# Vision tower, two layers on eight cores: token means by one-column matmuls, score products summed directly behind q/k, values behind them, the two softmaxes mixed without a reciprocal, transfers reordered

## The chip, the cores and the metric

The kernel runs on the eight cores of one Trainium2 chip, each with two of the sixteen images. Nothing is exchanged between the cores. The time is the device time of the slowest core in microseconds (us); a profiled execution also gives each core's span, from its first to its last instruction, which is some 2 us shorter. TensorE (PE; its weight loads are PEld), VectorE (DVE), ScalarE (ACT), GpSimd (POOL) and SyncE (SP) each work through a queue of their own in order and wait for each other by semaphores.

## The reference, cut to what matters

Each image becomes 38 tokens of 256 features: a class row, a second class row and 36 patch rows.

```python
h = tok(x)                                          # patches @ W + b, class rows, positions
h = h + attn0(layernorm(h))                         # differential attention, below
h = h + ffn0(layernorm(h));  h = h + attn1(layernorm(h));  h = h + moe(layernorm(h))

# attn0: heads are the axis that attends, at each token by itself
scores = einsum('bsnd,bsmd->bsnm', q, k) / HEAD_DIM ** 0.25     # 8 x 8 heads, depth 16, twice
attn1, attn2 = softmax(scores1) @ v, softmax(scores2) @ v
a = attn1 - lam * attn2
a = a * rsqrt(mean(a * a) + EPS) * ln_w + ln_b
return (a * (1 - LAMBDA_INIT)) @ Wo
```

The root mean square makes `a` free of any factor that is common to a row of heads, as long as the epsilon takes the same factor squared.

## The kernel before, in words

A core holds its 2 x 38 = 76 tokens in 76 partitions. All is float32 unless marked. Each engine's program is written out by hand in one function per engine; the order in the text is the order on the engine, and there is no scheduler. `wait(name)` is a semaphore wait on an event that another engine (or, for steps that depend on each other, the same engine) raises; `step` waits for the instruction just issued.

**Token stage.** `embed_sb` holds patches and patch weights in six chunks of 128 rows and comes in three transfers; TensorE sums six products and one for class, bias and positions (`rows_sel_sb`, L339) into PSUM. VectorE takes statistics from there (L775, L776), subtracts the mean into `hc0` in two halves (L779), and TensorE turns these (L347, with the identity out of `const_sb`). ScalarE copies them to `hc0T`.

**q, k, v.** `wqkv_sb` comes in three transfers: q and k of the first attention, of the second, and the values. TensorE multiplies all three in that order (L356). Nothing is normalised here: the reciprocal deviation `rstd0`, by POOL, enters as the scale of the exponentials.

**Scores.** For the first attention sixteen products `prod0[d]` of a q and a k dimension, four by VectorE (L801) and twelve by POOL (L1057, in three instructions of four), are summed by TensorE with the identity as stationary operand (L377). The second attention's scores are a product and a sum on VectorE alone (L806, L808). VectorE takes both maxima (L813), subtracts (L814), ScalarE takes both exponentials at once (L666), VectorE sums them (L816), forms `mix0 = -lambda * sum0 / sum1` (L817, L818) and the mixture `amix = p0 + mix0 * p1` (L820, L821). That is the mixture times `sum0`, and the epsilon gets `sum0` squared (L831, L832).

**Values.** `prodv[m]` is the values of head m times the mixture's column, m = 0 to 4 by VectorE (L827), 5 to 7 by POOL (L1067). TensorE turns and sums them (L403, "terms"); ScalarE squares and copies (L673, L674), TensorE sums the squares by head (L411).

**Beside it.** ScalarE's queue between the q/k copies and the exponentials: copy of the values (L661), wait for `w0_sb`, centre the output weights `wo0` (L641 twice, L644 twice). TensorE's queue has, between the sums and the terms, `wob` (L386, eight issues of one column, waits for the centred `wo0`) and a mean (L314). POOL's queue: wait for `const_sb`, casts and masks (L1038 to L1046), the power for `rstd0` (L1025), the twelve products. `keep_warm(n)` issues n products of 256 bf16 columns whose result is nowhere used; they are called fillers here (L296). A float32 product is two issues on TensorE and stands as two in the trace.

**Transfers.** All large ones are in SP's queue in the order of use; `rows_sel_sb` is issued by ScalarE.

## Time and profile before

| | us |
|---|---|
| time, median of 3 runs | 68.07 (67.84 to 68.19) |
| the profiled execution: time | 68.0 |
| its span, slowest core (6) | 66.2 |
| spans of all cores 0 to 7 | 65.6, 65.0, 65.6, 65.7, 65.5, 66.1, 66.2, 65.6 |
| busy on core 6: PE, DVE, ACT, POOL | 59.5, 31.8, 20.8, 14.8 |

The trace is that of one execution. A matmul's end is modelled, and busy time of TensorE includes the fillers. "[0.59 <-DMA ...]" behind a line is idle time of the engine ahead of it and what ended it. The granted clock of TensorE is shown as a share of 2.4 GHz: 1.00 is that, 0.50 is 1.2 GHz.

### The profile page before, as it was taken

The page shows a single profiled execution, that of the slowest core. Times are in us where ns is not written, and L with a number is a line of the kernel's source. Part 1 is how long each engine was busy: PE and PEld are TensorE (multiplying, and loading weights), DVE is VectorE, ACT ScalarE, POOL GpSimd, SP SyncE. Part 2 cuts the span into 40 slices and gives each one's busy share as a digit, 9 for nine tenths or more (in the row PEclk, how much of TensorE's full clock was granted, in tenths as well). Part 3 has the DMA queues.
Part 4 walks back from the last instruction along what each step waited for, and adds up shares of the span by engine and source line. Part 5 has one row for each costly group of instructions (what it writes and reads, how often), then busy time and mean ns, then how long its engine had stood idle before and what let it go on. Part 6 is the DMA issues. An engine that isn't in the chain of part 4 may idle for free.

```text
span 66.2 us, 1305 instructions; the slowest of 8 cores (65.0 to 66.2 us)
## 1 busy us (share of the span) xinstructions
PE 59.5 (90%) x500; PEld 50.5 (76%) x500; DVE 31.8 (48%) x107; ACT 20.8 (31%) x59; POOL 14.8 (22%) x41
## 2 busy tenths in 40 slices
PE   4997988979999989999999999999999999999700
PEld 3663455649999975887877788999999999999500
DVE  1000009389048915207677889579799711000520
ACT  2400001416639939312412612832430111031200
POOL 6900006696202981030400400110000000000030
PEclk9999999999999999999999999999999999999999
DMA  0899999989999999996100000000000000000001
GB/s 0 250 228 185 281 280 349 297 309 280 318 351 351 356 361 317 337 361 243 59 5 0 5 0 0 0 10 0 0 0 0 0 0 0 10 0 0 0 0 50
DMA packets 2470, 9.26 MB, mean 140 GB/s; under 512 B 448, under 2 KB 800, under 8 KB 1696
## 3 DMA queue, kind: packets, MB, share of 16 engines
q1 hardware_dynamic: 2400, 9.11, 43.4%
q10 hardware_dynamic: 64, 0.06, 0.4%
q8 instruction: 4, 0.07, 0.4%
q14 instruction: 2, 0.02, 0.1%
HBM read 9.09 MB, written 0.08 MB: 139 GB/s over the span
## 4 chain that ended last, share of the span: by engine, by line
PE 39%; issue 31%; DMA 16%; SPq 4%; DVE 3%; POOL 2%; POOLq 1%; ACT 0%; DVEq 0%
DMA wqkv_sb<-in_wqkv 16%; PE psum L296 9%; PE psum L305 7%; PE psum L377 3%; PE psum L314 3%; PE psum L463 3%; POOL rstd L1025 2%; SPq L264 2%; PE psum L356 2%; PE psum L403 2%; PE psum L321 1%; SPq L267 1%; PE psum L386 1%; PE psum L505 1%; PE psum L472 1%
## 5 line engine op out<-in xcount | busy, mean ns | idle before, releaser
L296 PE MATMUL psum<-still 128*128 128x256 bf16 x84 | 13.4, 309 | 0.9 <-POOL still L1027 0.9
L580 PE MATMUL psum<-wide,w_sb 128*128 128x128 f32 x112 | 13.5, 275 | 0.0
L580 PEld LDWEIGHTS psum<-wide,w_sb 128*128 128x128 f32 x112 | 13.1, 192 | 0.0
L296 PEld LDWEIGHTS psum<-still 128*128 128x128 bf16 x84 | 9.0, 113 | 3.0 <-POOL still L1027 0.9
L1025 POOL TENSOR_TENSOR rstd<-var,expo 76x1 f32<-76x1 f32 (+2 forms) x5 | 3.0, 605 | 31.6 <-DVE var L1001 19.7
L775 DVE BATCH_NORM_STATS2 stats<-psum 76x6 f32<-76x256 f32 x1 | 0.4, 429 | 8.9 <-PE psum L336 8.9
L596 PE MATMUL psum<-wide,wo_sb 128*128 128x128 f32 x32 | 4.6, 282 | 0.0
L596 PEld LDWEIGHTS psum<-wide,wo_sb 128*128 128x128 f32 x32 | 4.0, 192 | 0.0
L336 PE MATMUL psum<-embed_sb 128*76 128x256 f32 x12 | 3.2, 392 | 0.9 <-DMA embed_sb<-in_embed 0.9
L731 ACT ACTIVATE wide<-up_b 128x76 f32<-128x76 f32 x6 | 1.5, 264 | 7.1 <-DVE up_b L962 7.1
L305 PE MATMUL psum<-wide,wl_sb 128*128 128x128 f32 x24 | 3.7, 287 | 0.0
L356 PE MATMUL psum<-wqkv_sb,hc0T 128*76 128x256 f32 x12 | 3.0, 387 | 0.6 <-DMA wqkv_sb<-in_wqkv 0.4
L336 PEld LDWEIGHTS psum<-embed_sb 128*76 128x76 f32 x12 | 1.7, 158 | 2.2 <-DMA embed_sb<-in_embed 1.8
L997 DVE TENSOR_TENSOR yc<-psum,xbo 128x76 f32<-128x76 f32 x2 | 0.5, 238 | 5.8 <-PE psum L596 5.8
L653 ACT ACTIVATE hc0T<-psum 128x76 f32<-128x76 f32 x2 | 0.4, 234 | 8.9 <-PE psum L347 8.9
L305 PEld LDWEIGHTS psum<-wide,wl_sb 128*128 128x128 f32 x24 | 3.1, 191 | 0.2
L356 PEld LDWEIGHTS psum<-wqkv_sb,hc0T 128*76 128x76 f32 x12 | 1.6, 146 | 1.7 <-DMA wqkv_sb<-in_wqkv 1.2
L1067 POOL TENSOR_TENSOR prodv<-amix,v 76x256 f32<-76x256 f32 x3 | 1.8, 626 | 4.1 <-DVE amix L821 4.1
L305 PE MATMUL psum<-wide,w_sb 128*128 128x128 f32 x16 | 2.6, 295 | 0.1
L962 DVE TENSOR_TENSOR up_b<-psum,b_tok 128x76 f32<-128x76 f32 x5 | 1.2, 234 | 3.1 <-PE psum L580 2.7
L305 PEld LDWEIGHTS psum<-wide,w_sb 128*128 128x128 f32 x16 | 2.1, 190 | 0.5 <-issue 0.5
L377 PE MATMUL psum<-prod,const_sb 76*76 76x64 f32 x32 | 2.3, 231 | 0.0
(201 smaller groups left out, 104.5 us busy)
## 6 DMA issues: line engine op xcount, KB each, us to landing
w_sb<-in_w SPq DMA_DIRECT2D x4, 1024.0 KB, 17.9
wl_sb<-in_wl SPq DMA_DIRECT2D x1, 1024.0 KB, 11.4
wo_sb<-in_wo SPq DMA_DIRECT2D x1, 1024.0 KB, 14.5
embed_sb<-in_embed SPq DMA_DIRECT2D x3, 332.0 KB, 5.6
wqkv_sb<-in_wqkv SPq DMA_DIRECT2D x3, 256.0 KB, 9.1
w_sb<-in_w SPq DMA_DIRECT2D x1, 640.0 KB, 9.9
const_sb<-in_const SPq DMA_DIRECT2D x1, 218.5 KB, 8.4
out<-y SPq DMA_DIRECT2D x1, 80.0 KB, 1.7
```

The source lines that it names most:

```text
L296: mm(o, still[:, :].to_broadcast([P, P]), still[:, :].to_broadcast([P, WARM]), start=not started, stop=not started, skip_group_check=True)
L305: last = mm(dst[j], w[:, c, j * P:(j + 1) * P], x[:, c, :], start=(c == 0), stop=(c == EC - 1))
L314: last = mm(bank[7][:, 0:TP], neg_row_means[:, c:c + 1].to_broadcast([P, P]), x(c), start=False, stop=(stop and c == EC - 1))
L336: last = mm(o, patches_sb[:, c, :], tok_w_sb[:, c, :], start=(c == 0), stop=(c == PC - 1))
L356: last = mm(o[0:T, 0:E], hc0T[:, c, :], wqkv_sb[:, i, c, :], start=(c == 0), stop=(c == EC - 1))
L377: last = mm(s0[:, 0], ident[0:T, 0:T], prod0[0:T, d].rearrange("p n m -> p (n m)"), start=(k == 0), stop=(k == D0 - 1))
L463: last = mm(value_rows[b], keys, wv1[:, c, :], start=(c == 0), stop=(c == EC - 1))
L580: last = mm(o, w1_sb[:, f, c * NX + e, :], xm[:, e, c, :], start=(e == 0 and c == 0), stop=(f < FB and e == NX - 1 and c == EC - 1))
L596: last = mm(bank[5 + j][:, 0:TP], wo2_sb[:, f, j * P:(j + 1) * P], hT[:, f, :], start=(f == 0), stop=(f == FC - 1))
L731: fn(hT[:, f, 0:T], x, ACT.Gelu).then_inc(ev["ff_ready"], 1)
L1025: return tt(dst, x, exponents, ALU.pow)
L1067: tt(prodv[0:T, m, :].rearrange("p (n e) -> p n e", n=H0), amix[0:T, :, m].unsqueeze(2).to_broadcast([T, H0, V0]), v0[0:T, m * V0:(m + 1) ...
```

## The change

- The token mean is found on TensorE too. `nm_tok[:, c]` is minus the mean over the features of each weight row of chunk c, by ScalarE for even and by VectorE for odd chunks, `nm_rows` the same for the class and position rows. One-column products with the same stationary patches give minus the mean of each token. VectorE copies it and centres; statistics (for the variance alone) follow behind.
- TensorE's queue: the sixteen score products are summed right behind q and k, the values, the means and `bo` behind the sums. Fillers: 10 become 4 behind the tokens, 6 + 6 around the sums go, 12 and 5 ahead of the terms become 2 and 4, the 4 within the terms go.
- The mixture is `p0 * sum1 - lambda * p1 * sum0`, without a reciprocal, and the epsilon gets `(sum0 * sum1)` squared.
- SP's queue: `rows_sel_sb` behind the second token transfer, the constants in two parts (the first with the identity, lambda and the norm's weights; new semaphore `d_ident`), the second part behind the q/k weights. POOL's program is not touched, and ScalarE's only ahead of `hc0T`.

```diff
@@ sync
-            sp.dma_start(const_sb[:], const).then_inc(d_const, 16)
-            for i in range(3):
+                if i == 1:
+                    sp.dma_start(rows_sel_sb[:], rows_sel).then_inc(d_rows, 16)
+            sp.dma_start(const_sb[:, 0:FIRST], const[:, 0:FIRST]).then_inc(d_ident, 16)
+            for i in range(2):
                 sp.dma_start(wqkv_sb[:, i], wqkv[:, i]).then_inc(d_qkv[i], 16)
+            sp.dma_start(const_sb[:, FIRST:], const[:, FIRST:]).then_inc(d_const, 16)
+            sp.dma_start(wqkv_sb[:, 2], wqkv[:, 2]).then_inc(d_qkv[2], 16)
@@ tensor
+                if c % 2:
+                    wait("tok_mean_act", c // 2 + 1)
+                    wait("tok_mean_dve", c // 2 + 1)
+                    for k in (c - 1, c):
+                        last = mm(mean0_out, patches_sb[:, k, :], nm_tok[:, k:k + 1], start=(k == 0), stop=(k == PC - 1))
...
+                    wait("rows_mean")
+                    mm(mean0_out, sel_sb[:, :], nm_rows[:, :], start=False, stop=False)
-            keep_warm(10, started=False)
-            pe.wait_ge(d_const, 16)
+            keep_warm(4, started=False)
+            pe.wait_ge(d_ident, 16)
...
             wait("s0_ready")
-            keep_warm(12)
+            keep_warm(2)
             wait("amix_ready")
-            keep_warm(5)
+            keep_warm(4)
@@ scalar
-            act.dma_start(rows_sel_sb[:], rows_sel).then_inc(d_rows, 16)
+            for c in range(0, PC, 2):
+                act.wait_ge(d_embed[c * TOK_LOADS // PC], 16)
...
+                fn(junk[:, :], tok_w_sb[:, c, :], ACT.Copy, scale=-1.0 / E,
+                   accum_out=nm_tok[:, c:c + 1]).then_inc(ev["tok_mean_act"], 1)
@@ vector
+            step(nc.vector.tensor_copy(neg_mean0[0:T, :], mean0_out))
+            for c in range(EC):
+                f = slice(c * P, (c + 1) * P)
+                ts(hc0[0:T, f], h0[:, f], neg_mean0[0:T, :], None, ALU.add).then_inc(ev["hc0_ready"], 1)
             step(nc.vector.bn_stats(stats0[0:T, :], h0))
...
-            step(nc.vector.reciprocal(inv0[0:T, :], sums0[0:T, 1]))
-            step(stt(out=mix0[0:T, :], in0=sums0[0:T, 0], scalar=neg_lam[0:T, :], in1=inv0[0:T, :], op0=ALU.mult,
-                     op1=ALU.mult))
-            step(tt(a1[0:T], scores[:, 1], mix0[0:T, :].unsqueeze(2).to_broadcast([T, H0, H0]), ALU.mult))
-            tt(amix[0:T], scores[:, 0], a1[0:T], ALU.add).then_inc(ev["amix_ready"], 1)
+            stt(out=a1[0:T], in0=scores[:, 1], scalar=neg_lam[0:T, :], in1=over_keys[0], op0=ALU.mult, op1=ALU.mult)
+            step(tt(a0[0:T], scores[:, 0], over_keys[1], ALU.mult))
+            tt(amix[0:T], a0[0:T], a1[0:T], ALU.add).then_inc(ev["amix_ready"], 1)
```

TensorE's queue between the last q/k product and the terms, before (`psum<-prod` are the score sums, `psum<-still` fillers, `wqkv_sb,hc0T` the value product, `lnwb_s,w_sb` is `wob`):

```order
L356 MATMUL psum<-wqkv_sb,hc0T 76x256 [waits d_qkv2]
L356 MATMUL psum<-wqkv_sb,hc0T 76x256
L361 MATMUL psum<-const_sb,neg_mean 128x128 [waits mean0_ready]
L366 MATMUL psum<-const_sb,mean_mat 128x1 [waits ones_ready]
L366 MATMUL psum<-const_sb,mean_mat 128x1
L296 MATMUL psum<-still 128x256 x6
L377 MATMUL psum<-prod,const_sb 76x64 [waits prod0_dve]
```

The sums wait here until all of this is through. And now, from the last score sum to the first filler:

```order
L384 MATMUL psum<-prod,const_sb 76x64 [waits prod0_pool]
L384 MATMUL psum<-prod,const_sb 76x64 x3
L391 MATMUL psum<-wqkv_sb,hc0T 76x256 [waits d_qkv2]
L391 MATMUL psum<-wqkv_sb,hc0T 76x256
L394 MATMUL psum<-const_sb,neg_mean 128x128 [waits hc0_ready]
L398 MATMUL psum<-const_sb,mean_mat 128x1 [waits d_const,ones_ready]
L398 MATMUL psum<-const_sb,mean_mat 128x1
L405 MATMUL psum<-lnwb_s,w_sb 128x1 [waits wo0_ready,lnb_ready]
L405 MATMUL psum<-lnwb_s,w_sb 128x1 x3
L322 MATMUL psum<-lnb_row,nm_o 128x128 x2
L304 MATMUL psum<-still 128x256 [waits s0_ready]
```

The value product, the mean and `bo` have moved from ahead of the score sums to behind them, and the fillers on either side of the sums are gone.

ScalarE's queue in the changed kernel, from the copy of q and k to the exponentials (`psum<-psum,rstd`); these rows are the same as before but for line numbers:

```order
L680 ACTIVATE qk<-psum 76x256 [waits qk0_done]
L682 ACTIVATE k<-psum 76x128 [waits qk1_done]
L684 ACTIVATE v<-psum 76x96 [waits v0_done]
L658 ACTIVATE junk,nm_o<-w_sb 128x256 [waits d_w0]
L658 ACTIVATE junk,nm_o<-w_sb 128x256 [waits s_act]
L661 ACTIVATE w_sb<-w_sb,nm_o 128x256 [waits s_act]
L661 ACTIVATE w_sb<-w_sb,nm_o 128x256
L689 ACTIVATE psum<-psum,rstd 76x2x64 [waits s0_ready,rstd0_ready]
```

Nothing moved in it: the copy of the values and the centring of `wo0` still stand ahead of the exponentials.

SP's queue now, up to the attention's output weights:

```order
L268 DMA embed_sb<-in_embed 128x664 x2
L270 DMA rows_sel_sb<-in_rows_sel 48x332
L268 DMA embed_sb<-in_embed 128x664
L271 DMA const_sb<-in_const 128x194
L273 DMA wqkv_sb<-in_wqkv 128x512 x2
L274 DMA const_sb<-in_const 128x243
L275 DMA wqkv_sb<-in_wqkv 128x512
L276 DMA w_sb<-in_w 128x1280
```

The second part of the constants, 243 of 437 columns, has moved behind two of the three q/k/v transfers.

## Rows read from the trace of the kernel before

**Rows 1.** The page's first line.

```profile
span 66.2 us, 1305 instructions; the slowest of 8 cores (65.0 to 66.2 us)
```

**Rows 2.** Timeline of core 6, token stage: start us, us, engine, line, operation, tiles.

```profile
6.78 1.09 PE L336 MATMUL psum<-embed_sb 128*76 128x256 f32 x4 [0.59 <-DMA embed_sb<-in_embed]
...
8.74 1.09 PE L336 MATMUL psum<-embed_sb 128*76 128x256 f32 x4 [0.29 <-DMA embed_sb<-in_embed]
...
9.87 0.43 DVE L775 BATCH_NORM_STATS2 stats<-psum 76x6 f32<-76x256 f32 x1 [8.86 <-PE psum L336]
...
10.55 0.61 DVE L779 TENSOR_SCALAR hc<-psum,mean 76x128 f32<-76x128 f32 x2
```

**Rows 3.** Groups by line, core 6, 28 to 29 us: xcount, busy us, mean ns.

```profile
L326 PE MATMUL psum<-mean_col,sq 128*76 128x1 f32 x4 | 0.4, 206 | 0.0
```

**Rows 4.** Timeline of core 6, POOL's casts to the maxima.

```profile
10.56 0.21 POOL L1038 CAST causal_b<-const_sb 38x38 bf16<-38x38 f32 x1 [7.09 <-DMA const_sb<-in_const]
...
12.03 0.70 POOL L1025 TENSOR_TENSOR rstd<-var,expo 76x2 f32<-76x2 f32 x1
...
13.27 1.79 POOL L1057 TENSOR_TENSOR prod<-qk 76x256 f32<-76x256 f32 x3 [0.53 <-ACT qk L657]
13.30 0.42 DVE L801 TENSOR_TENSOR prod<-psum,qk 76x256 f32<-76x256 f32 x1 [0.99 <-ACT qk L657]
...
14.01 1.09 PE L356 MATMUL psum<-wqkv_sb,hc0T 128*76 128x256 f32 x4 [0.37 <-DMA wqkv_sb<-in_wqkv]
...
15.23 1.22 DVE L808 TENSOR_REDUCE psum<-prod 76x64 f32<-76x1024 f32 x1
...
16.19 2.34 PE L377 MATMUL psum<-prod,const_sb 76*76 76x64 f32 x32
...
18.63 0.29 DVE L813 TENSOR_REDUCE mx<-psum 76x16 f32<-76x128 f32 x1 [2.17 <-PE psum L377]
```

**Rows 5.** Stretches of core 6: us, busy by engine, clock, DMA share, GB/s.

```profile
11.00:13.00 2.00, 1.74 (x8) 1.22 (x9) 1.21 (x10) 0.79 (x4) 1.68 (x7) 1.00 1.07 313
```

**Rows 6.** Timeline of core 6, the value copy to the fillers ahead of the terms.

```profile
15.13 0.25 ACT L661 ACTIVATE v<-psum 76x96 f32<-76x96 f32 x1 [1.19 <-PE psum L356]
...
15.62 0.42 ACT L641 ACTIVATE junk<-w_sb 128x256 f32<-128x256 f32 x1 [0.25 <-DMA w_sb<-in_w]
...
16.71 0.91 ACT L644 ACTIVATE w_sb<-w_sb,nm_o 128x256 f32<-128x256 f32 x2
...
19.03 0.95 PE L386 MATMUL psum<-lnwb_s,w_sb 128*128 128x1 f32 x8
19.34 0.33 ACT L666 ACTIVATE psum<-psum,rstd 76x128 f32<-76x128 f32 x1 [1.73 <-DVE psum L814]
...
20.03 0.20 DVE L817 RECIPROCAL inv<-sums 76x8 f32<-76x8 f32 x1
...
20.37 2.06 PE L296 MATMUL psum<-still 128*128 128x256 bf16 x17
...
20.78 0.22 DVE L821 TENSOR_TENSOR amix<-psum,a 76x64 f32<-76x64 f32 x1
```

**Rows 7.** Timeline of core 6, POOL's value products and the terms.

```profile
21.08 1.80 POOL L1067 TENSOR_TENSOR prodv<-amix,v 76x256 f32<-76x256 f32 x3 [4.14 <-DVE amix L821]
...
22.67 0.61 PE L296 MATMUL psum<-still 128*128 128x256 bf16 x4
...
23.12 0.82 PE L403 MATMUL psum<-const_sb,prodv 76*128 76x76 f32 x10
```

**Rows 8.** Timeline of core 2, the last work of TensorE.

```profile
61.53 0.52 PE L617 MATMUL psum<-mean_col,sq 128*76 128x1 f32 x4 [0.40 <-ACT sq L737]
61.91 0.39 PE L621 MATMUL psum<-const_sb,yg 128*76 128x128 f32 x2
```

**Rows 9.** Stretch of core 2 behind that, columns as in rows 5.

```profile
63.50:65.50 2.00, 0.00 (x0) 0.00 (x0) 0.00 (x0) 0.00 (x0) 0.00 (x0) 0.50 0.15 41
```

**Rows 10.** Timeline of core 6, the twenty fillers at the start.

```profile
0.90 4.44 PE L296 MATMUL psum<-still 128*128 128x256 bf16 x20 [0.90 <-POOL still L1027]
```

**Rows 11.** Timeline of core 0, the second token block.

```profile
6.90 1.09 PE L336 MATMUL psum<-embed_sb 128*76 128x256 f32 x4 [1.16 <-DMA embed_sb<-in_embed]
```

**Rows 12.** Timeline of core 7, POOL's first cast.

```profile
9.58 0.21 POOL L1038 CAST causal_b<-const_sb 38x38 bf16<-38x38 f32 x1 [6.12 <-DMA const_sb<-in_const]
```

More of the change, by code:

```diff
@@ L357, in _ @@
                 last.then_inc(ev[name], 1)
-            wait("mean0_ready")
-            mm(bank[7][:, 0:TP], neg_mean0[0:T, :].to_broadcast([T, P]), ident[0:T, 0:TP], start=True, stop=False)
-            wait("ones_ready")
-            for c in range(EC):
-                last = mm(bank[3][:, EC:EC + 1], mean_mat[:, :], part["bo"][:, c:c + 1], start=(c == 0), stop=(c == EC - 1))
-            last.then_inc(ev["bo_mean"], 1)
-            keep_warm(6)
             dims = [*range(POOL_DIMS, D0), *range(POOL_DIMS)]
@@ L379, in _ @@
             last.then_inc(ev["sum0_done"], 1)
-            keep_warm(6)
+            pe.wait_ge(d_qkv[2], 16)
+            for c in range(EC):
+                last = mm(bank[2][0:T, 0:E], hc0T[:, c, :], wqkv_sb[:, 2, c, :], start=(c == 0), stop=(c == EC - 1))
+            last.then_inc(ev["v0_done"], 1)
+            wait("hc0_ready", EC)
+            mm(bank[7][:, 0:TP], neg_mean0[0:T, :].to_broadcast([T, P]), ident[0:T, 0:TP], start=True, stop=False)
+            wait("ones_ready")
+            pe.wait_ge(d_const, 16)
+            for c in range(EC):
+                last = mm(bank[3][:, EC:EC + 1], mean_mat[:, :], part["bo"][:, c:c + 1], start=(c == 0), stop=(c == EC - 1))
+            last.then_inc(ev["bo_mean"], 1)
             wait("lnb_ready")
@@ L770, in _ @@
             nc.vector.memset(mean_col[:, :], 1.0 / E).then_inc(ev["ones_ready"], 1)
+            for c in range(1, PC, 2):
+                dve.wait_ge(d_embed[c * TOK_LOADS // PC], 16)
+                step(red(nm_tok[:, c:c + 1], tok_w_sb[:, c, :], AX, ALU.add))
+                ts(nm_tok[:, c:c + 1], nm_tok[:, c:c + 1], -1.0 / E, None, ALU.mult).then_inc(ev["tok_mean_dve"], 1)
+                if c == 3:
+                    dve.wait_ge(d_rows, 16)
+                    step(red(nm_rows[:, :], rows_sb[:, :], AX, ALU.add))
+                    ts(nm_rows[:, :], nm_rows[:, :], -1.0 / E, None, ALU.mult).then_inc(ev["rows_mean"], 1)
             wait("proj_done")
+            wait("mean0_done")
             h0 = bank[2][0:T, 0:E]
+            step(nc.vector.tensor_copy(neg_mean0[0:T, :], mean0_out))
+            for c in range(EC):
+                f = slice(c * P, (c + 1) * P)
+                ts(hc0[0:T, f], h0[:, f], neg_mean0[0:T, :], None, ALU.add).then_inc(ev["hc0_ready"], 1)
             step(nc.vector.bn_stats(stats0[0:T, :], h0))
             step(nc.vector.bn_aggr(mean0[0:T, :], stats0[0:T, :]))
-            for c in range(EC):
-                f = slice(c * P, (c + 1) * P)
-                ts(hc0[0:T, f], h0[:, f], mean0[0:T, 0:1], None, ALU.subtract).then_inc(ev["hc0_ready"], 1)
             ts(var0[0:T, 0:1], mean0[0:T, 1:2], LN_EPS, None, ALU.add)
             ts(var0[0:T, 1:2], mean0[0:T, 1:2], LN_EPS, 1.0 / SCALE0, ALU.add, ALU.mult).then_inc(ev["var0_ready"], 1)
-            ts(neg_mean0[0:T, :], mean0[0:T, 0:1], -1.0, None, ALU.mult).then_inc(ev["mean0_ready"], 1)
-            dve.wait_ge(d_const, 16)
+            dve.wait_ge(d_ident, 16)
             step(tt(lam_p[:], lam_sb[:, :, 0, :], lam_sb[:, :, 1, :], ALU.mult))
```

31 lines of the change are left out of this document (21 added, 10 removed).

## The prediction

> **What bounds the kernel now.** I read the spans first: core 6 is the slowest, 66.2 us [rows 1] in an execution of 68.0 us, so 1.8 us lie around the span, and 68.0 is the median of the runs (68.07) within 0.1%. Every sum below is made on core 6, and 1.8 us are added. All other cores end between 65.0 and 66.1. The first-to-last chain is one string of dependent small steps. Only its middle third (10 to 24 us) is touched, and the transfers have all landed long before the weights of the last stage are used, so a microsecond won or lost by 24 us is won or lost at the end. I then went through the stretch in order of time, asking at each step what ends the last wait.
>
> Tokens: TensorE waits for the second and third block of the token input, then works through them in 1.09 us each; VectorE starts the statistics when the last product is out (9.87, from 8.74 + 1.09) and the centred tokens begin at 10.55 [rows 2]. Scores: the q/k copy ends the wait of POOL for its twelve of the sixteen products (13.27 to 15.06), while TensorE stands for the third block of q/k/v weights until 14.01, does the values, two small jobs and six fillers, and sums the score products only from 16.19 to 18.53. VectorE has its own half of the scores at 15.23 + 1.22 = 16.45 and idles 2.2 us until the maxima at 18.63 [rows 4]. That idle time is what the change is after. Softmax: the exponentials start at 19.34, right behind the subtraction. ScalarE is free then, because its queue (copy of the values, centring of `wo0`) was through by 16.71 + 0.91 = 17.62 [rows 6].
>
> **Part by part: the means.** A float32 product is issued twice, so the two mean products behind each pair of chunks are four issues of one column. Four such issues take 0.4 us at another place [rows 3]. Behind the second block they and the two for the rows add about 0.4 + 0.2 us to TensorE, which was idle 0.29 us before the third block [rows 2]: the third block starts at about 8.95 in place of 8.74. Behind it come 0.35 us more, then a copy of one column (0.2 with its wait, as for the small reciprocal [rows 6]). So the centring starts at 8.95 + 1.09 + 0.35 + 0.2 = 10.6, against 10.55. What leaves the path (statistics, 0.67 us) is paid back by the columns. I take +0.05, bounds -0.15 (columns hidden in the load waits) and +0.4 (third block never waited for). The six reductions of weight chunks run on ScalarE and VectorE, both idle until 9.8, so they cost nothing. The statistics now follow the centring, and the lambda work after them; VectorE had 0.99 us to spare ahead of its first product and keeps some 0.3.
>
> **The transfers.** The second half of the constants is now queued behind the first two blocks of q/k weights. POOL's queue still waits for *all* constants before its casts, and its products stand behind these: 10.56 (constants here) to 12.03 for casts and masks, 0.70 for the power, free at 12.73 [rows 4]. With 2 x 256 KB more ahead at 313 GB/s [rows 5] the constants come 1.7 us later, at 12.25; POOL is free at 12.25 + 2.17 = 14.4 and not at 12.73. Its products start 1.15 us later than 13.27 and end at 16.2. Bounds: 11.9 (a quicker stream) and 13.2 (just ahead of the third weight block, which landed at 13.96 on this core). On cores whose constants came near 9.6, as core 7's [rows 12], POOL just makes it.
>
> **The sum of the scores.** It now waits for nothing but these products. The last four of sixteen are 8 of 32 issues, 8/32 of 2.34 = 0.6 us [rows 4]: done at 16.8 in place of 18.53. Step gain 1.7 us, and the maxima would begin at 16.9.
>
> **The values behind it.** This is the step that I hold decisive. The value product, 1.09 us for its four issues [rows 4], now ends at 17.85. ScalarE's queue is unchanged: it waits for the values, copies them, centres `wo0`, and only then may take the exponentials. From the copy (0.25 long) to the centring I estimate 0.15 us, as an engine starts its next step before one is quite over; the centring takes 15.62 to 17.62 = 2.0 us [rows 6]: exponentials from 17.85 + 0.03 + 0.15 + 2.0 = 20.03. Before it was 19.34. The 1.7 us won turn into 0.7 lost, since what was hidden under the sum (the centring, 2.0) now lies behind it. Waiting behind ScalarE: `wob` on TensorE [rows 6] needs the centred `wo0` and starts at 20.03 too.
>
> **The mixture.** From the reciprocal (20.03) over `mix` and `a1` to the mixture (20.78) there were four dependent steps; two of them, 0.49 us, go, and one independent product (pitch about 0.13) comes: -0.36 us. The extra product for the epsilon (some 0.3 us) lies behind the last of VectorE's value products, beside POOL's.
>
> **Fillers.** The four between the turned products (22.67, 0.61 us long) kept the last ten behind 23.12, though POOL's last product was there at 21.08 + 1.80 = 22.88 [rows 7]. Without them the last turn could end near 23.15 instead of 23.94, but the epsilon chain, one step longer, lets the next sum start only some 0.5 us earlier. I take -0.5 (bounds -0.2 and -0.8). TensorE must be ready: wob, the mean and six fillers are 0.95 + 0.5 + 0.77 = 2.2 us behind the centring, the first value product is there 2.0 behind it. About even.
>
> Sum with the clock as before: +0.7 - 0.36 - 0.5 = -0.16, 66.04 + 1.8 = 67.85 us; cores with early constants gain about 0.45. I call this case 67.7.
>
> **The clock.** Twenty-seven fillers leave this stretch and six more the place ahead of the turned tokens. TensorE now has, behind the values, one short product, four one-column issues, then nothing from about 18.4 to 20.03 (1.6 us), then eight one-column issues. In the kernel before fillers bridge all of this. How the granted clock answers to this, one place shows: on core 2 the last work is 0.77 us of one- and 128-column issues [rows 8] with a pause of 0.4 us ahead, it ends at 62.30, and by 63.5 the granted clock is 0.50, the 1.2 GHz level, after 1.2 us of rest [rows 9]. A pause of 1.16 us ahead of the second token block did not do it on core 0 [rows 11]. The new place has the longer pause and sparse work on both sides, so I expect the fall on several of the eight cores, each at its own moment. What it costs: twenty fillers at the start take 4.44 us, 0.22 each [rows 10], against 0.12 each later (17 in 2.06) [rows 6]: pace 1.8 times slower, for about four microseconds of filled work there. Behind the centring TensorE has 2.2 + 1.38 (sixteen turned products) = 3.6 us of work at full pace with 0.2 to 0.3 us of slack. Four slow microseconds do the work of 2.2, so at most 1.8 is lost; falls that come later or where others are waited for cost less: 0.8 to 1.8, I take 1.3. If core 6's kind falls, 67.85 + 1.3 = 69.15; if only quicker cores do, 65.6 - 0.45 + 1.5 + 1.8 = 68.45. The forecast between the two is 68.8.
>
> **Rivals.** (a) The clock holds: 67.7 us, faster by 0.5%. This is the other side, with one mechanism: a pause of 1.6 us between bursts is not enough to lower the clock. For it speaks the early load wait [rows 11], against it core 2's end [rows 8, 9]. It decides if the granted clock still is 1.00 when `wob` starts. The Trainium skill, "TensorE: Matmul & The Clock Gate", section "Why this matters for your kernels", asks only that TensorE has no pause between bursts that is far longer than this one; by that rule the clock holds and 67.7 us would be right. The trace of before speaks against it as a sufficient rule, since core 2 fell after 1.2 us of rest.
> (b) The constants come only with the third weight block (13.2): POOL 0.95 later than summed, all behind it as well, 68.8 even with the full clock; with the fall up to 69.9.
> (c) ScalarE's queue isn't the bound, and the gain of the sum arrives: exponentials at 16.9 + 0.7 = 17.6, then 1.7 + 0.36 + 0.5 = 2.5 faster, 65.5 us. Against it stands that ScalarE works strictly in its order in every row.
>
> **How the numbers follow.** Clock falls: 0.55, 68.8 us, its own range 68.2 to 69.6. (a) 0.30, 67.2 to 68.2. (b) 0.10. (c) 0.05. The range 67.2 to 69.7 leaves out (c) and the ends of (b) and the fall. A measurement of this kernel can tell 0.5%, 0.34 us, from no change. Faster (below 67.73): over half of (a) and (c), 0.22. Same (to 68.41): the rest of (a) and the mildest falls, 0.20. Slower: 0.58.
>
> **What would show it.** Right: maxima on VectorE near 17 and not 18.6; ScalarE's copy of the values about 1.1 us behind the last score product and the exponentials 2.1 us behind that copy; TensorE's largest pause of 1.5 us ahead of `wob`; POOL's casts near 12; granted clock 0.50 on some cores around 20 to 24 us, where the turned products and fillers lie wider apart. Wrong: granted clock 1.00 throughout (then a), or exponentials directly behind the subtraction (then c), or POOL's casts beyond 13 (then b). If the centring starts beyond 10.9, the one-column products were under-priced.

## The result, and the profile after

| | median, us | span of the profiled run | granted clock, mean per core |
|---|---|---|---|
| before | 68.13 (67.84 to 68.32) | 66.2 | 0.984 to 1.000 |
| after | 72.62 (71.76 to 74.12) | 70.4, in a run of 72.2 | 0.891 to 0.983 |

The changed kernel is slower: ratio 1.0575, 95% interval 1.0511 to 1.0638. An execution counts as slow, and is left out of every ratio, when one die is over 1% behind the other at a lower clock or the time is over 1.5% above the kernel's fastest; so the ratio rests on the executions of 72.2 and 71.76 us, and the medians of all four against four, 72.62 and 68.13, would give 1.066. I had forecast 68.8 us with a range of 67.2 to 69.7, so the side was right, and the time lies 2.9 us above the upper end.

The page of the changed kernel, its first line and the slices of TensorE and its clock (40 slices of 1.76 us):

```profile
span 70.4 us, 1290 instructions; the slowest of 8 cores (66.6 to 70.4 us)
...
PE   4996749899972998999999999999999999999710
...
PEclk9999995555999955569999999999999999999995
```

The digit 5 is a granted clock of half speed, 1.2 in place of 2.4 GHz. On this core, core 5, it stands twice: from about 10.6 to 17.4 us, and from 24.2 to 31 us. Where [rows 1] named 66.2 us for the slowest core, there are now 70.4. By core (span, mean clock over the span), where core 3 is the quickest; its clock is 1.00 until 64 us and falls only at the end of the program, behind the last matmuls, as that of most cores of the kernel before does:

```profile
core 1: 70.0 us, clock 0.891
core 2: 67.8 us, clock 0.934
core 3: 66.6 us, clock 0.983
...
core 5: 70.4 us, clock 0.891
core 6: 69.4 us, clock 0.916
```

The stretches of core 5 (us, then busy us of PE, PEld, DVE, ACT and POOL, the clock, the DMA share, GB/s):

```profile
8.00:10.60 2.60, 1.15 (x7) 0.80 (x6) 0.57 (x2) 0.51 (x2) 0.00 (x0) 1.00 0.94 246
10.60:17.40 6.80, 6.52 (x29) 4.36 (x27) 3.50 (x15) 1.22 (x5) 4.17 (x12) 0.50 1.02 319
17.40:21.00 3.60, 3.24 (x36) 2.92 (x34) 2.51 (x4) 0.85 (x4) 0.94 (x1) 0.99 1.00 317
21.00:24.20 3.20, 1.82 (x16) 1.80 (x17) 1.61 (x6) 3.10 (x11) 0.65 (x2) 1.00 0.97 353
24.20:31.00 6.80, 6.55 (x43) 5.84 (x42) 3.12 (x11) 3.80 (x8) 3.09 (x8) 0.51 1.00 347
```

Ahead of each stretch at 0.50 lies one in which TensorE was busy for about half of the time (1.15 of 2.60 and 1.82 of 3.20 us). The timeline of core 5 shows what it did there:

```profile
8.04 0.23 PE L358 MATMUL psum<-nm_rows,rows_sel_sb 48*76 48x1 f32 x2
...
9.73 1.13 PE L344 MATMUL psum<-embed_sb 128*76 128x256 f32 x4 [1.46 <-DMA embed_sb<-in_embed]
10.65 0.59 PE L351 MATMUL psum<-nm_tok,embed_sb 128*76 128x1 f32 x4
...
12.87 3.67 PE L374 MATMUL psum<-wqkv_sb,hc0T 128*76 128x256 f32 x8 [0.28 <-ACT hc0T L676]
...
19.04 1.04 PE L391 MATMUL psum<-wqkv_sb,hc0T 128*76 128x256 f32 x4
19.39 0.29 DVE L845 TENSOR_REDUCE mx<-psum 76x16 f32<-76x128 f32 x1
20.11 0.25 ACT L684 ACTIVATE v<-psum 76x96 f32<-76x96 f32 x1 [3.27 <-PE psum L391]
...
21.33 0.91 ACT L661 ACTIVATE w_sb<-w_sb,nm_o 128x256 f32<-128x256 f32 x2
22.14 0.31 ACT L689 ACTIVATE psum<-psum,rstd 76x128 f32<-76x128 f32 x1
22.38 1.02 PE L405 MATMUL psum<-lnwb_s,w_sb 128*128 128x1 f32 x8 [1.74 <-ACT w_sb L661]
23.26 0.22 DVE L852 TENSOR_TENSOR amix<-a 76x64 f32<-76x64 f32 x1
23.80 1.02 PE L304 MATMUL psum<-still 128*128 128x256 bf16 x6
24.61 2.23 PE L420 MATMUL psum<-const_sb,prodv 76*128 76x76 f32 x16
```

Both parts of the working can be read here. The first is ScalarE's queue: the maxima come at 19.39 directly behind the score sum, but then ScalarE copies the values (20.11), centres `wo0` until about 22.1 and only then takes the exponentials (22.14), 2.03 us behind the copy; in [rows 4, 6] 0.71 us lay between maxima and exponentials, here 2.75. The second is the clock: TensorE stands 1.46 us ahead of the third token block and 1.74 us ahead of `wob` (L405, one column wide), and each time its clock falls during the work behind (at 10.65 and 24.3 us). The eight q/k products take 3.67 us (1.92 in the profiled run of a_wobfill, at full clock), the sixteen turned products 2.23 (1.30 in that of a_fill, below).

A pause of 1.74 us ahead of `wob` stands on all eight cores. On seven of them the clock falls 0.5 to 2.4 us after `wob` begins, and stays low for 3.4 us (core 4), 6.8 us (five cores) or 10.2 us (core 6). On the eighth, core 3, it does not fall:

```profile
20.75 1.02 PE L405 MATMUL psum<-lnwb_s,w_sb 128*128 128x1 f32 x8 [1.74 <-ACT w_sb L661]
...
22.83 1.30 PE L420 MATMUL psum<-const_sb,prodv 76*128 76x76 f32 x16
```

So the same pause, in the same work, did it on seven cores and not on one.

Starts in us, the median of the eight cores of each profiled run, for some of the kernels that are told of below:

| | third token block | POOL's casts | POOL's products | maxima | exponentials | mixture |
|---|---|---|---|---|---|---|
| before | 8.71 | 9.76 | 13.24 | 18.01 | 18.73 | 20.16 |
| after | 9.31 | 12.62 | 14.91 | 17.71 | 20.55 | 21.66 |
| a_wobfill | 9.25 | 12.21 | 14.34 | 17.09 | 19.89 | 21.01 |
| best_late | 9.21 | 10.00 | 13.73 | 16.96 | 19.67 | 20.77 |
| best | 9.11 | 9.75 | 13.64 | 16.87 | 17.69 | 18.80 |
| b_cols | 9.25 | 9.97 | 13.77 | 18.54 | 19.25 | 20.68 |
| b_mix | 9.08 | 9.84 | 13.60 | 18.37 | 19.09 | 20.22 |

### The profile page after: what moved, and what is told of

Same layout as the page of the kernel before. It is cut to its first block, busy times and chain, and to the rows that moved or that the text cites. A ratio compares the mean times of both kernels' runs of the same rounds, so it can differ in the third digit from the quotient of the medians.

```text
span 70.4 us, 1290 instructions; the slowest of 8 cores (66.6 to 70.4 us)
## 1 busy us (share of the span) xinstructions
PE 61.3 (87%) x481; PEld 52.8 (75%) x481; DVE 34.4 (49%) x115; ACT 22.1 (31%) x65; POOL 14.7 (21%) x41
## 3 DMA queue, kind: packets, MB, share of 16 engines
q1 hardware_dynamic: 2608, 9.18, 41.9%
## 4 chain that ended last, share of the span: by engine, by line
PE 45%; issue 30%; DMA 11%; ACT 3%; DVE 3%; POOL 2%; SPq 2%; POOLq 1%; DVEq 0%; ACTq 0%
DMA embed_sb<-in_embed 11%; PE psum L304 7%; PE psum L313 7%; PE psum L374 5%; PE psum L384 4%; PE psum L420 3%; PE psum L322 3%; PE psum L480 3%; POOL rstd L1058 2%; PE psum L344 2%; PE psum L405 1%; PE psum L329 1%; ACT junk L658 1%; PE psum L391 1%; SPq L268 1%
## 5 line engine op out<-in xcount | busy, mean ns | idle before, releaser
L597 PEld LDWEIGHTS psum<-wide,w_sb 128*128 128x128 f32 x112 | 13.1, 192 | 0.0
L304 PE MATMUL psum<-still 128*128 128x256 bf16 x51 | 10.3, 358 | 0.9 <-POOL still L1060 0.9
L304 PEld LDWEIGHTS psum<-still 128*128 128x128 bf16 x51 | 6.1, 128 | 2.7 <-POOL still L1060 0.9
L798 DVE TENSOR_REDUCE nm_tok<-embed_sb 128x1 f32<-128x256 f32 x3 | 1.3, 420 | 7.0 <-DMA embed_sb<-in_embed 7.0
L374 PE MATMUL psum<-wqkv_sb,hc0T 128*76 128x256 f32 x8 | 3.7, 640 | 0.3 <-ACT hc0T L676 0.3
L671 ACT ACTIVATE junk<-embed_sb 128x256 f32<-128x256 f32 x3 | 1.3, 417 | 6.7 <-DMA embed_sb<-in_embed 6.7
L384 PEld LDWEIGHTS psum<-prod,const_sb 76*76 76x76 f32 x32 | 3.0, 178 | 0.4 <-DVE prod L833 0.2
L384 PE MATMUL psum<-prod,const_sb 76*76 76x64 f32 x32 | 2.9, 260 | 0.0
L313 PEld LDWEIGHTS psum<-wide,w_sb 128*128 128x128 f32 x16 | 2.6, 232 | 0.3 <-issue 0.2
```

Source lines behind the costliest of these rows:

```text
L304: mm(o, still[:, :].to_broadcast([P, P]), still[:, :].to_broadcast([P, WARM]), start=not started, stop=not started, skip_group_check=True)
L313: last = mm(dst[j], w[:, c, j * P:(j + 1) * P], x[:, c, :], start=(c == 0), stop=(c == EC - 1))
L374: last = mm(o[0:T, 0:E], hc0T[:, c, :], wqkv_sb[:, i, c, :], start=(c == 0), stop=(c == EC - 1))
L384: last = mm(s0[:, 0], ident[0:T, 0:T], prod0[0:T, d].rearrange("p n m -> p (n m)"), start=(k == 0), stop=(k == D0 - 1))
L597: last = mm(o, w1_sb[:, f, c * NX + e, :], xm[:, e, c, :], start=(e == 0 and c == 0), stop=(f < FB and e == NX - 1 and c == EC - 1))
```

## The experiments

My theory after the result: the change at full clock costs next to nothing, and the clock, which falls where TensorE pauses, costs the rest; and of what the change does at full clock, ScalarE's order takes away the gain. Rivals: the late transfers and the queue cost it all; or the number of fillers, and not the one long pause, decides over the clock. All ratios are against the kernel before on the same chip. In several kernels the clock of a single core or a few falls in some executions and not in others. Their medians mix both, and a ratio is given of the undisturbed executions, where there is one. A core's mean clock tells such a fall: it is 0.982 or more in every execution that is not lengthened by one. By this sign the kernel before falls too, on one or two cores, and some 3 us longer then: in 6 of 16 executions on the chip of a_fill, a_order, a_order_fill and b_nofill, in 1 of 13 on that of a_light, a_light_rows, best and b_mix, in none of 25 on the third. So counts of falls say less where the chips differ. Only the profiled execution of a kernel has a trace, so of the others it is known that a clock fell, and not where.

**a_fill: the changed kernel with TensorE kept at work**, by fillers (in the order of the diff) behind the rows' mean, behind the tokens, ahead of the score sum and ahead of `wob`.

```diff
+                    keep_warm(5, started=False)
-            keep_warm(4, started=False)
+            keep_warm(10, started=False)
+            keep_warm(4, started=False)
             last.then_inc(ev["bo_mean"], 1)
+            keep_warm(12)
```

> The changed kernel with fillers in TensorE's pauses (5 ahead of the third token block, 10 in place of 4 behind the tokens, 4 ahead of the score sums, 12 ahead of wob); nothing else. Theory 1, the clock: the 4.5 us lost are the granted clock at 0.50 for about 6.8 us a core, which comes from the pauses. Then the clock is 1.00 on all cores up to the end and the time 67.6 to 68.5. Rival, the queues: ScalarE's centring of wo0 behind the values and the late constants cost most of it, and the slow clock lies beside them; then the time stays above 70 though the clock is full.

68.63 us, ratio 1.0054 (1.0029 to 1.008), 0.1 us above the expected 67.6 to 68.5 and far from the rival's 70; in the profiled run every core's clock is 0.98 to 1.00, and in one of the ten executions a core falls (70.26 us). Nothing else of the change was altered, so the clock is worth 1.0575 − 1.0054 = 0.052 of 68.1 us, 3.5 us (4.0 by the medians, 72.62 − 68.63), less whatever the added fillers cost. Core 0, timeline:

```profile
19.20 1.50 PE L304 MATMUL psum<-still 128*128 128x256 bf16 x12
...
20.84 0.31 ACT L692 ACTIVATE psum<-psum,rstd 76x128 f32<-76x128 f32 x1
21.07 1.02 PE L408 MATMUL psum<-lnwb_s,w_sb 128*128 128x1 f32 x8 [0.38 <-ACT w_sb L664]
...
23.16 1.30 PE L423 MATMUL psum<-const_sb,prodv 76*128 76x76 f32 x16
```

The exponentials are about as late as in the changed kernel (20.37 in the median of the cores, there 20.55), yet 3.5 us are back: the pause ahead of `wob` is 0.38 us, and the turned products take 1.30 us.

**a_order: the changed kernel, ScalarE centres `wo0` ahead of the value copy; a_order_fill: that with a_fill's fillers.**

```diff
-            wait("v0_done")
-            fn(v0[0:T, NV * V0:E], v0_psum[:, NV * V0:E], ACT.Copy).then_inc(ev["v0_ready"], 1)
             act.wait_ge(d_w0, 16)
             center(wo0, nm_o0).then_inc(ev["wo0_ready"], 1)
+            wait("v0_done")
+            fn(v0[0:T, NV * V0:E], v0_psum[:, NV * V0:E], ACT.Copy).then_inc(ev["v0_ready"], 1)
```

> The changed kernel with one step of ScalarE moved: the centring of wo0 ahead of the copy of the values, no fillers. The exponentials can then start 0.7 us behind the maxima, about 1.9 us earlier than in the changed kernel. Theory 1: TensorE's pause ahead of wob goes with it (from 1.74 us to none), so the later fall of the clock is rarer; the early one on two cores stays. Time 69 to 71.5. Rival, the queues: nearly all of the loss is ScalarE's order, so 68 or less.

> Both edits. If both theories add up: exponentials right behind the subtraction and the full clock, 66.0 to 67.3, so faster than the kernel before. If the clock alone mattered: as with the fillers alone, 67.6 to 68.5.

a_order: 69.0 us (67.51 to 72.0), at the lower end of what was expected, and a core's clock fell in all four executions. In its profiled run of 72.0 seven cores have spans of 63.9 to 64.4 us, and core 7, whose clock is down from 17.8 to 31.4 us, has 70.2. The fall begins behind the score sum, and not at either of the two places of the changed kernel. So seven cores are 0.6 to 1.1 us quicker than the quickest core of before (65.0), and one gives it all away: the time is that of the slowest of eight. a_order_fill: 67.98 (67.75 to 69.92), ratio 0.9948 (0.9916 to 0.998), and not the 66.0 to 67.3 expected; in three of the seven executions, the profiled one among them, cores fell in spite of all the fillers. The exponentials came 1.6 us earlier than in a_fill (18.81, the median of the cores), but the twelve fillers ahead of `wob`, which filled a pause in a_fill, now stood in its way: fillers that are sized for one order are a cost in another. Core 0 of a_order_fill, timeline:

```profile
19.14 1.50 PE L304 MATMUL psum<-still 128*128 128x256 bf16 x12
...
20.48 0.95 PE L408 MATMUL psum<-lnwb_s,w_sb 128*128 128x1 f32 x8
```

`wo0` was centred by 17.4 us there, and `wob` waits for nothing but the fillers. On core 0 of a_order it starts at 18.43.

**b_nofill: the kernel before with the changed kernel's few fillers, nothing else.**

```diff
-            keep_warm(10, started=False)
+            keep_warm(4, started=False)
-            keep_warm(6)
-            keep_warm(6)
-            keep_warm(12)
+            keep_warm(2)
             wait("amix_ready")
-            keep_warm(5)
+            keep_warm(4)
-                if k == 3:
-                    keep_warm(4)
```

> The kernel before with the fillers of the changed one (10 to 4, 6 and 6 to none, 12 to 2, 5 to 4, and none within the terms), all else as before. Pauses here stay short, since the values, means and wob still follow each other; the longest is the wait for the mixture. Theory 1 in the form pause of 1.7 us with sparse work around it: the clock stays at 1.00 on most cores and the time is 67.0 to 68.2, a little faster, as sums and terms start earlier. Rival: the number of fillers alone decides, the clock falls as in the changed kernel, 70 or more.

70.19 us, ratio 1.0282 (1.0252 to 1.0312): a miss, and the rival was right. There is no pause of 1.7 us in this kernel. Core 7, timeline and stretches:

```profile
18.11 1.00 PE L384 MATMUL psum<-lnwb_s,w_sb 128*128 128x1 f32 x8
...
18.97 0.69 PE L314 MATMUL psum<-lnb_row,nm_o 128*128 128x128 f32 x4
...
19.50 0.38 PE L296 MATMUL psum<-still 128*128 128x256 bf16 x2
...
20.80 1.04 PE L296 MATMUL psum<-still 128*128 128x256 bf16 x4 [0.92 <-DVE amix L817]
...
21.63 2.23 PE L399 MATMUL psum<-const_sb,prodv 76*128 76x76 f32 x16
```

```profile
18.00:20.00 2.00, 1.88 (x18) 1.59 (x16) 1.07 (x4) 0.88 (x4) 0.00 (x0) 1.00 0.94 300
20.00:22.00 2.00, 1.20 (x7) 0.91 (x8) 1.88 (x6) 1.95 (x5) 1.18 (x3) 0.61 0.97 352
22.00:26.00 4.00, 3.75 (x27) 3.29 (x26) 1.64 (x8) 2.35 (x6) 2.56 (x8) 0.50 0.99 338
```

Seven of eight cores have a mean clock of 0.917 to 0.940 (only core 1 has 0.988, and the same pause of 0.92 us). On core 7 the clock falls at 20.4, within the pause. On cores 0 and 3 it falls ahead of theirs (0.46 and 0.50 us long), while TensorE is busy without a break. Core 0, stretches:

```profile
16.60:18.60 2.00, 2.00 (x26) 2.00 (x25) 0.71 (x3) 0.54 (x2) 0.00 (x0) 0.99 1.03 297
18.60:28.80 10.20, 9.49 (x55) 7.88 (x53) 4.97 (x18) 5.88 (x15) 3.75 (x9) 0.50 0.99 337
```

What TensorE had there were score products of 64 columns, the eight one-column issues of `wob` and those of 128 columns behind them; its last pause of over 0.35 us, 0.76 long, had ended at 11.3. So neither the length of the one pause nor a pause at all is what decides, and my term "removed fillers, −0.5 us" was by itself a cost: alone it makes the kernel before 2.8% slower. Its chip is the one on which the kernel before falls too, but there one core at a time and in 6 of 16 executions, here seven or eight cores in each of four.

**b_cols: the kernel before with the token means by one-column products, nothing else (with the new wait of the value product for the statistics).**

```diff
+                    for k in (c - 1, c):
+                        last = mm(mean0_out, patches_sb[:, k, :], nm_tok[:, k:k + 1], start=(k == 0), stop=(k == PC - 1))
-            step(nc.vector.bn_stats(stats0[0:T, :], h0))
-            step(nc.vector.bn_aggr(mean0[0:T, :], stats0[0:T, :]))
+            step(nc.vector.tensor_copy(neg_mean0[0:T, :], mean0_out))
```

> The kernel before with the means by one-column products only (transfers, fillers and the rest as before; the value product also waits for the statistics, which come first by a microsecond). My sum said +0.05 us (bounds -0.15 and +0.4), so 68.0 to 68.3 against 68.1. Rival: what leaves the path, 0.67 us from projection to centring, is the gain, 67.5 or less.

68.26 us, ratio 1.003 (1.0009 to 1.0051), so +0.2 us, as expected. The columns give nothing and cost little.

**b_mix: the kernel before with the softmaxes mixed without reciprocal, nothing else.**

```diff
-            step(nc.vector.reciprocal(inv0[0:T, :], sums0[0:T, 1]))
-            step(stt(out=mix0[0:T, :], in0=sums0[0:T, 0], scalar=neg_lam[0:T, :], in1=inv0[0:T, :], op0=ALU.mult,
-                     op1=ALU.mult))
-            step(tt(a1[0:T], scores[:, 1], mix0[0:T, :].unsqueeze(2).to_broadcast([T, H0, H0]), ALU.mult))
-            tt(amix[0:T], scores[:, 0], a1[0:T], ALU.add).then_inc(ev["amix_ready"], 1)
+            over_keys = [sums0[0:T, i].unsqueeze(2).to_broadcast([T, H0, H0]) for i in range(2)]
+            stt(out=a1[0:T], in0=scores[:, 1], scalar=neg_lam[0:T, :], in1=over_keys[0], op0=ALU.mult, op1=ALU.mult)
+            step(tt(a0[0:T], scores[:, 0], over_keys[1], ALU.mult))
+            tt(amix[0:T], a0[0:T], a1[0:T], ALU.add).then_inc(ev["amix_ready"], 1)
+            step(tt(sums_both[0:T, :], sums0[0:T, 0], sums0[0:T, 1], ALU.mult))
```

> The kernel before with the mixture without reciprocal and its epsilon, nothing else. My sum said -0.36 us for the two dependent steps less. But twelve and five fillers stand ahead of the terms: the five are issued only behind the mixture and move with it. So 67.7 against 68.1, or no difference if the fillers ahead of the mixture (two microseconds behind the mean) end later than it.

68.12 us, ratio 1.0011 (0.9987 to 1.0035): no difference, the second of the two outcomes named. The step itself is quicker, 20.22 − 19.09 = 1.13 us from the exponentials to the mixture in place of 1.43. Core 0, timeline:

```profile
20.64 2.07 PE L296 MATMUL psum<-still 128*128 128x256 bf16 x17
20.75 0.22 DVE L820 TENSOR_TENSOR amix<-a 76x64 f32<-76x64 f32 x1
...
22.54 0.56 PE L403 MATMUL psum<-const_sb,prodv 76*128 76x76 f32 x6
...
22.94 0.61 PE L296 MATMUL psum<-still 128*128 128x256 bf16 x4
...
23.39 0.82 PE L403 MATMUL psum<-const_sb,prodv 76*128 76x76 f32 x10
```

In this kernel TensorE goes through seventeen fillers until 22.54 and four more until 23.39, and POOL's last product is there at 21.05 + 1.81 = 22.86. What VectorE won stands in front of TensorE's fillers.

**a_light, a_light_rows, best: steps towards a version that is faster than both.** a_light is a_order with ten fillers behind the tokens and four ahead of the score sum. a_light_rows puts the transfer of the selected rows back on ScalarE's queue as well. best also moves the second part of the constants back ahead of the q/k weights.

```diff
-                if i == 1:
-                    sp.dma_start(rows_sel_sb[:], rows_sel).then_inc(d_rows, 16)
+            act.dma_start(rows_sel_sb[:], rows_sel).then_inc(d_rows, 16)
...
+            sp.dma_start(const_sb[:, FIRST:], const[:, FIRST:]).then_inc(d_const, 16)
             for i in range(2):
                 sp.dma_start(wqkv_sb[:, i], wqkv[:, i]).then_inc(d_qkv[i], 16)
-            sp.dma_start(const_sb[:, FIRST:], const[:, FIRST:]).then_inc(d_const, 16)
```

> The changed kernel with the centring of wo0 ahead of the copy of the values, and fillers only where TensorE waits ahead of the score sums (10 in place of 4 behind the tokens, 4 ahead of the sums), none ahead of wob and none between the token blocks. Clock theory: full clock on most cores, and without the twelve fillers ahead of wob, which stood in the way once wo0 is early, the cores end near the 64.2 us of the kernel with the moved step alone: 66.0 to 67.3. If the clock falls on single cores all the same, the time is 68 or more with spans of 64 to 65 on the others.

> The same with the transfer of the class and position rows back on ScalarE's queue, at the start. Theory 3, the third token block is late in the changed kernel (9.2 to 9.7 against 8.2 to 9.2) because the rows' transfer of short packets stands ahead of it: then the third block starts 0.4 to 0.8 us earlier on the median core and the time falls by as much. Rival: the block's landing differs from run to run by as much, whatever the queue; then no difference beyond 0.2 us.

> The same and the second part of the constants back ahead of the q/k weights, so that POOL's casts are done before its products are wanted. POOL's products then start with VectorE's, and the sums end 0.5 to 1 us earlier (15.5 to 16 behind centred tokens at 10.5); the time falls by up to 0.8 us against the kernel with the rows alone. Rival: the q/k weights come later and hold TensorE, no gain.

a_light: 68.18 us (66.97 to 68.97) and not the 66.0 to 67.3 hoped for; a core fell in all four executions, which is the other case that was named. a_light_rows: 67.83 (66.08 to 69.42), undisturbed executions (two of four) 0.9724 (0.9666 to 0.9781). best: 65.83 us (65.69 to 66.07), ratio 0.9671 (0.963 to 0.9713), with no core's clock down in any of its four executions. The constants' place is worth at most 0.0053 x 68.1 = 0.4 us at full clock, and the two intervals overlap: the casts come 1.7 us earlier (9.75, a_light_rows 11.43), but from the centring to the maxima both take 6.2 us in the median. So the expected 0.5 to 1 us at the sums did not come. Core 0 of best, timeline:

```profile
16.25 0.91 ACT L660 ACTIVATE w_sb<-w_sb,nm_o 128x256 f32<-128x256 f32 x2
16.61 1.04 PE L390 MATMUL psum<-wqkv_sb,hc0T 128*76 128x256 f32 x4
...
17.69 0.25 ACT L686 ACTIVATE v<-psum 76x96 f32<-76x96 f32 x1 [0.54 <-PE psum L390]
...
17.84 0.32 ACT L689 ACTIVATE psum<-psum,rstd 76x128 f32<-76x128 f32 x1
18.08 1.03 PE L404 MATMUL psum<-lnwb_s,w_sb 128*128 128x1 f32 x8
```

The centring is over when the values come, the exponentials follow the copy after 0.15 us, and `wob` starts with no pause that the line names. The rows' place in the queue shows in a count: on how many cores is a DMA the last thing that the third token block waits for? With the rows on SyncE's queue between the second and third block 7 of 8 (a_order), 7 (a_light), 7 (a_wobfill), 6 (a_fill), 5 (a_order_fill), and 8 in the changed kernel, the longest wait there 1.83 us; with the rows on ScalarE's queue 2 (a_light_rows), 0 (best), 1 (best_late), 0 (best_nofill), 1 (b_cols), the longest 0.52; among the kernels without the one-column products 4 (before), 4 (b_nofill) and 0 (b_mix), the longest 0.66. The block itself is at most 0.4 us later by that (9.18 in a_light, 8.82 in a_light_rows, where 0.4 to 0.8 were expected), but the pause moves from ahead of the second block to ahead of the third, where one-column products stand on both sides. Whether that is what lowers the clock is not shown. For it speaks that of the six kernels with the rows on SyncE's queue 22 of 39 executions had a fallen core, of the five on ScalarE's queue, with the columns, 4 of 32; but fillers, chips and the constants' place differ among them. The one pair that differs in this edit alone has 4 of 4 (a_light) and 2 of 4 (a_light_rows). Against the pause as the only cause stand core 3 of a_order, which waits 1.78 us ahead of the third block and does not fall, and core 2 of a_light_rows, which falls at 9.8 us with 1.15 us ahead of the second block.

**a_wobfill: the changed kernel with the twelve fillers ahead of `wob` alone.** The edit is the last line of a_fill's.

> The changed kernel with one edit, twelve fillers in TensorE's pause ahead of wob. My prediction's account was that this pause with the sparse work around it lowers the clock. If so, the fall at 18 to 25 us goes from all cores, and only the early fall (two of eight cores in the profiled run) stays: most cores near 66.5, the slowest 68 to 69, time 69 to 71. Rival, the whole stretch from the tokens to the sums is too thin: the clock falls on most cores as before, 71.5 or more.

70.31 us as the median of ten, 67.98 to 73.05; undisturbed executions 1.0026 (0.9992 to 1.006). The profiled execution is one of these (68.19 us, spans 65.7 to 66.4), and no core falls in it: the late fall, which seven of eight cores had, is gone there. In the other six two to six of the cores fall, while the changed kernel had fallen on nearly all cores in each of its executions. The time is as expected (69 to 71 us). That the falls that are left are the early ones, behind the third token block, is a conclusion from the edit; no trace shows one. Two places, each with its own cover, is the account that fits best, and a_order's core 7 shows that there can be others.

**best_late: best with ScalarE's order as in the changed kernel, and the twelve fillers ahead of `wob`.** It takes back a_order's edit and adds a_fill's last line.

> The fastest version with ScalarE's order as in the changed kernel (values copied, then wo0 centred, then the exponentials) and the twelve fillers in the pause that this makes. It prices that order alone at full clock: the exponentials start 2.0 us behind the earliest moment, so 65.83 + 1.7 to 2.0 = 67.5 to 67.8. Rival: later work (the table load, the second centring) absorbs part of it: 66.5 to 67.

67.75 us, ratio 0.9942 (0.9914 to 0.9969), in the middle of what was expected; the clock is 0.98 to 1.00 on all cores of the profiled run, and a core falls in one of the ten executions. Against best that is (0.9942 − 0.9671) x 68.1 = 1.8 us for ScalarE's order at full clock, with the fillers in the pause that it makes. Core 2, timeline:

```profile
17.96 0.25 ACT L685 ACTIVATE v<-psum 76x96 f32<-76x96 f32 x1 [3.22 <-PE psum L390]
...
19.18 0.91 ACT L661 ACTIVATE w_sb<-w_sb,nm_o 128x256 f32<-128x256 f32 x2
20.00 0.31 ACT L690 ACTIVATE psum<-psum,rstd 76x128 f32<-76x128 f32 x1
20.23 1.02 PE L405 MATMUL psum<-lnwb_s,w_sb 128*128 128x1 f32 x8 [0.38 <-ACT w_sb L661]
```

2.04 us from the copy to the exponentials, 0.15 in best.

**best_nofill: best with the changed kernel's few fillers** (four behind the tokens in place of ten, none ahead of the score sum).

> The fastest version with the changed kernel's own few fillers (4 behind the tokens, none ahead of the sums). If the fillers in that stretch carry the clock, it falls on single cores and the slowest is at 66 to 70, the others at 63 to 64: time 66.5 to 70. If the pauses alone decided, they are short here (0.7 us at most) and the time is 65.8 as with the fillers.

65.75 us (65.52 to 65.99), ratio 0.9666 (0.9627 to 0.9704), spans 63.0 to 64.1, no core's clock down. It is as fast as best, and it has exactly the changed kernel's fillers: with the queue and the transfers mended the waits behind the tokens that the fillers bridged are short (the longest on core 6 is 0.41 us, between 9 and 25 us, in the profiled run), and the clock stayed up without them in four executions. It differs from a_order in the transfers alone, and a_order, on another chip, had a fallen core in all four of its own. That rare falls, like those of the kernel before, are gone as well, four executions cannot tell.

## Why the prediction was wrong, point by point

- **The term that failed is the clock, "0.8 to 1.8, I take 1.3".** That it would fall, and where (behind the pause ahead of `wob`), was right on seven of eight cores. By a_fill it costs 3.5 us, by the undisturbed executions of a_wobfill (1.0575 − 1.0026) 3.7. Three things were missed in it. I took a fall of "about four microseconds" from the twenty fillers at the start; on core 5 each low stretch is 6.8 us, core 6 is down for 10.2, from 20.2 to 30.4 (rows below), and TensorE is the busy engine all along (6.55 of 6.80 us), so most slow microseconds lie on the path. At half the clock 6.8 us hold the work of 3.4, and 3.5 are lost. I had one place; cores 1 and 5 had fallen once already, behind the third token block. And I weighed "core 6's kind" and "only quicker cores", while seven of eight fell in the profiled run, so that the slowest core is one of those with two falls. Core 6 of the changed kernel, two stretches:

```profile
20.20:30.40 10.20, 9.95 (x57) 8.92 (x58) 4.62 (x16) 5.09 (x13) 3.73 (x9) 0.50 0.96 339
30.40:32.00 1.60, 1.51 (x14) 1.32 (x13) 0.35 (x2) 0.52 (x2) 0.00 (x0) 0.99 0.36 148
```

- **The mechanism behind the fall was told too narrowly.** I argued from the length of the pause, 1.6 us (1.74 in the trace). Core 3 has the same pause and keeps its clock; b_nofill falls on seven cores, on five of them in or behind a pause of 0.88 to 0.92 us, on two while TensorE was busy. Common to the late falls of both kernels is what TensorE did before: products of one or few columns, with or without a pause among them, where the kernel before had fillers. What exactly decides, and why one core falls and another does not, stays open. The fillers were priced as an obstacle (−0.5) when they were the cover. Rival (a), the clock holds, falls. The Trainium skill, "TensorE: Matmul & The Clock Gate", section "Why this matters for your kernels", asks for no pause between bursts of matmuls that is far longer than these; the trace does not bear that out as sufficient, since seven of eight cores of the changed kernel fell behind pauses of 1.74 us, and cores of b_nofill with less or none.
- **ScalarE's queue was worked out rightly, the gain ahead of it was read from an unusual core.** The order of the steps is as told: the values' copy, the centring, the exponentials 2.0 us behind the copy. The decisive step, the centring that comes to lie behind the values, was priced at 2.0 us and is worth 1.8 (best_late against best). Rival (c) falls: no kernel with this order has the exponentials directly behind the subtraction. But every sum was made on core 6, the only core of before where TensorE waited for the values' weights (0.37 us, [rows 4]). From the centring to the maxima it took 8.08 us, every other core 7.5. In the profiled run of a_wobfill, the change at full clock, core 6 took 6.36 us, a gain of 1.72 as predicted, but the other cores 6.0 to 6.7, a gain of some 1.1; and the centring itself starts 0.33 us later. So the maxima came 0.9 us earlier in the median (18.01 to 17.09) and not 1.7, and the exponentials 1.16 us later (18.73 to 19.89) and not 0.69. That a_wobfill's medians lie near the predicted times (casts 12.21 for 12.25, products 14.34 for 14.4, exponentials 19.89 for 20.03, mixture 21.01 for 21.11) is in part luck, as they are compared with a core that started late.
- **Rival (b), constants only with the third weight block, didn't happen on seven cores**: the casts start at 12.62 in the median. On core 4 they start at 13.26, beyond the 13 that I had named as its sign; that core has a span of 68.4 us and isn't the slowest.
- **The means**: predicted +0.05, bounds to +0.4; b_cols shows +0.2. On the changed kernel the centring starts at 10.96 in the median of the cores, beyond the 10.9 that I had named as a sign of under-priced columns. The columns aren't it alone: from the third block to the centring there are 1.65 us, in the kernel before 1.81. The block itself comes later (9.31, before 8.71). But it does so too with the transfers of before (b_mix 9.08, b_nofill 9.44), so how much of that is the change and how much differs from one execution or chip to the next stays open.
- **The mixture and the terms**: −0.36 by itself is −0.3 in the step and nothing at the end while the fillers stand (b_mix). With them gone it counts. From the medians of a_wobfill: exponentials +1.16 us against before, the mixture +0.85 (21.01 − 20.16), the whole +0.0026 x 68.1 = +0.2, so 0.65 us are won behind the mixture; I had −0.5. The case "clock as before" was summed to 67.85, called 67.7, and is 68.2 us: the exponentials come 0.47 us later than summed, and 0.15 of it is won back behind the mixture.
- **What would have been the better forecast**: a low clock for a stretch of filled work and some more, on a kernel whose end is set by the slowest of eight cores, and not one fall with slack beside it. The profile of before gave a length for a fall only by the pace of the twenty fillers, and from it alone the 6.8 us could not be read.

## What to carry to other kernels

Fillers that look like obstacles may be what keeps TensorE's clock at 2.4 GHz. Before one takes them out, or puts a wait where they stood, mark the places where one-column work and pauses come together, and price a fall with all of the matmul work of the next 7 us or so at half pace (6.8 us on most cores here), on the slowest of the cores. When a product is moved ahead of another one, walk down the queue of the engine that copies its result: here the reorder was worth its gain only once ScalarE's centring stood ahead of the copy (67.75 against 65.83 us). Do the sum on an ordinary core as well as on the slowest. The best cover for the clock was no filler but a shorter wait.

## What was not expected of the hardware

- The granted clock fell 0.6 us into a pause, behind 2 us in which TensorE was busy for 1.88, most of it with one-column and short products (b_nofill, core 7), and stayed at 0.50 while TensorE was busy for 3.75 of 4.00 us. On core 0 of the same run it fell while TensorE was busy for all of 2.00 us. Sixteen turned products take 2.23 us there and 1.30 at full clock, 1.7 times as long; the eight `wob` columns take 0.95 to 1.03 us in every row shown here; where the clock falls late, they run ahead of it.
- One core alone may fall, in the kernel before as well (6 of 16 executions on one chip, none of 25 on another): in a_order's run of 72.0 us core 7 is 5.8 us behind the next (70.2 against 64.4), and in a_wobfill ten executions of one program spread over 5 us. A kernel whose clock falls by chance has not just a longer time but a wide one; best has 0.4 us from its fastest to its slowest of four.
